# Window attention: AV with the values stationary in 32-column tiles, softmax sums by a block of ones, reciprocals once per strip by DMA

**Profile.** The page is one execution under the profiler, slowest core; times in us unless marked ns, Lnnn a source line. Parts: engine busy times, 40 slices in busy tenths (PEclk is TensorE's granted clock), DMA queues, the critical chain, the costliest instruction groups (busy, mean ns, idle before and its releaser), DMA issues. The chain is left out here.

```text
span 5920.7 us, 245837 instructions
## 1 busy us (share of the span) xinstructions
PE 5770.8 (97%) x97543; PEld 4951.8 (84%) x97543; DVE 4346.4 (73%) x9391; ACT 3443.0 (58%) x6194; POOL 4165.2 (70%) x3630
## 2 busy tenths in 40 slices
PE   7999999999999999999999999999999999899987
PEld 6888888888888888888888888888888888788776
DVE  6888888888888888888888888888888888333333
ACT  4555555655565556555555655555655555455554
POOL 6888888888888888888888888888888888200000
PEclk9999999999999999999999999999999999999999
DMA  2333333333333333333333333333333333699998
GB/s 79 107 101 108 99 107 99 107 102 104 105 101 107 99 107 100 108 100 106 100 107 99 107 100 106 104 102 107 100 107 100 108 99 102 245 414 415 403 369 325
DMA packets 435639, 838.50 MB, mean 142 GB/s; under 512 B 23954, under 2 KB 225666, under 8 KB 435586
## 3 DMA queue, kind: packets, MB, share of 16 engines
q1 hardware_dynamic: 435586, 837.77, 42.2%
HBM read 420.21 MB, written 308.28 MB: 123 GB/s over the span
## 5 line engine op out<-in xcount | busy, mean ns | idle before, releaser
L294 POOL TENSOR_TENSOR lg<-lg,mx 113x784 f32<-113x784 f32 x1024 | 1736.1, 1695 | 862.7 <-DVE mx L604 862.7
L585 DVE TENSOR_TENSOR lg<-s_bank,bias 113x784 f32<-113x784 f32 x1024 | 997.1, 974 | 909.5 <-PE s_bank L379 909.5
L470 ACT ACTIVATE pT<-p_bank 98x784 f32<-98x784 f32 x1024 | 844.2, 824 | 848.9 <-PE p_bank L363 848.9
L395 PE MATMUL p_bank<-va,pT 98*64 98x34 f32 (+1 forms) x32768 | 1146.8, 221 | 3.4 <-ACT pT L470 3.4
L395 PEld LDWEIGHTS p_bank<-va,pT 98*64 98x64 f32 (+1 forms) x32768 | 1031.4, 130 | 141.5 <-ACT pT L470 4.7
L482 ACT ACTIVATE oT<-p_bank 128x196 f32<-128x196 f32 x1024 | 523.5, 511 | 1052.4 <-PE p_bank L408 1052.4
L604 DVE TENSOR_REDUCE mx<-lg 113x16 f32<-113x784 f32 x1024 | 981.1, 958 | 0.1
L363 PE MATMUL p_bank<-identity,lg 113*98 113x113 f32 x8192 | 964.7, 260 | 12.6 <-DVE on L597 11.1
L363 PEld LDWEIGHTS p_bank<-identity,lg 113*98 113x98 f32 x8192 | 822.0, 128 | 36.4 <-issue 12.1
L264 POOL TENSOR_TENSOR rs<-st,minus_half 112x14 f32<-112x14 f32 x260 | 674.1, 2593 | 20.4
L379 PEld LDWEIGHTS s_bank<-kB,qT 32*49 32x49 f32 x32768 | 384.7, 118 | 357.7 <-issue 284.8
(11 more groups left out here) (105 smaller groups left out, 8977.3 us busy)
## 6 DMA issues: line engine op xcount, KB each, us to landing
xr<-x_rec SPq DMA_DIRECT2D x102, 2048.0 KB, 15.8
x_rec<-rec SPq DMA_DIRECT2D x256, 784.0 KB, 4.6
va<-vv SPq DMA_DIRECT2D x1024, 104.1 KB
xs<-in_x SPq DMA_DIRECT2D x256, 392.0 KB, 5.0
rec<-in_x SPq DMA_DIRECT2D x256, 392.0 KB, 3.9
out<-yo SPq DMA_DIRECT2D x98, 1024.0 KB, 11.3
bias_runs<-in_rel_bias SPq DMA_DIRECT2D x14, 18.6 KB
wq_in<-in_w_q SPq DMA_DIRECT2D x1, 64.0 KB
```

The source lines that it names most:

```text
L294: nc.gpsimd.tensor_tensor(lv, lv, mx[d % 2][:, :, None].to_broadcast([QR, NH * GP, N]), ALU.subtract).then_inc(shifted, 1)
L395: mm = nc.tensor.matmul(p_bank[64 * i:64 * i + rows, 0, (g * HP + j) * 2 * VC:(g * HP + j + 1) * 2 * VC], pT[d % 2][:, col:col + rows], va ...
L470: nc.scalar.activation(pT[d % 2][:, :].rearrange("p (w n) -> p w n", n=N), p_bank[0:N2, :, :].rearrange("p g (w n) -> p (g w) n", n=64)[:, ...
L585: nc.vector.tensor_tensor(lg[d][:, :, :, :], s_bank[0:QR, :, 0:GP * N2].rearrange("p j (g e) -> p j g e", g=GP), bias[:, :, None, :].to_br ...
```

**Starting point.**

- time, median of 3 runs: 5923.6 us (5915.64 to 5924.63)
- profiled execution: its time, its span: 5922.46 us, 5920.7 us
- granted TensorE clock, mean: 0.997
- busy share of the span: PE, VectorE, ScalarE, GpSimd: 97%, 73%, 58%, 70%
- DMA, share of 16 engines: 42.2%
- VectorE bias add (line 585), maximum (line 604), one: 974 ns, 958 ns
- GpSimd subtraction (line 294), one: 1695 ns
- ScalarE Exp (line 470), one: 824 ns

**Reference program.**

```python
def _L0_conv_ref(x, w_q, w_k, w_v, w_o, b_o, rel_bias):   # on layernorm(x, eps 1e-6), in 4096 windows
    attn = jnp.einsum('bhnd,bhmd->bhnm', q * HS ** -0.5, k)
    attn = softmax(attn + rel_bias[_rel_index(7)])
    return einsum('bhnm,bhmd->bhnd', attn, v) @ w_o + b_o
x = x + _L0_conv_ref(_ln_c(x), ...)
t = to_tokens(x)
t = t + _L0_ffn_ref(_ln_t(t), ...)   # t @ W, batch norm, then a scan: y = sigmoid(wx + y @ V.T)
```

**Modification.** AV now has the values stationary: for each of four windows and four pairs of heads a 98 by 32 block of `va` (zeros fill the other window of the pair), at column tile 32j, and 49 columns of `pT` moving; the result comes out with channels on partitions, so the second transpose is gone. Four further products with a stationary block of ones (`ones2`) and 196 moving columns give each row's sum, repeated over the 16 channels of its head. ScalarE copies both out (`ou`, `den`). Once per strip SyncE spreads one row per head of `den` over 112 partitions (`dsp`), VectorE takes the reciprocal, SyncE gathers it in 8 rows (`rrow`) and spreads it to 128 partitions (`rden`), and GpSimd multiplies. The statistics go from GpSimd to VectorE but for the power, and `xn` goes from GpSimd to ScalarE. The stages of the output move later by half a strip to a strip. A block of `va` has 32 columns for 17 before. The diff, cut, indented less:

```diff
-SHARED = [("xT", 0, 1, 0, 0), ("xT", 1, 1, 0, 0), ("o", 0, -2, 0, 1), ("o", 1, -2, 0, 1),
-          ("k", 0, 1, 1, 0), ("k", 1, 1, 1, 0), ("x2T", 0, -2, 1, 1), ("x2T", 1, -2, 1, 1),
+SHARED = [("xT", 0, 1, 0, 0), ("xT", 1, 1, 0, 0), ("u", 0, -3, 0, 1), ("u", 1, -3, 0, 1),
+          ("k", 0, 1, 1, 0), ("k", 1, 1, 1, 0), ("o", 0, -2, 1, 1), ("o", 1, -2, 1, 1),
           ("v", 0, 1, 2, 0), ("v", 1, 1, 2, 1),
-          ("q", 0, 1, 3, 0), ("q", 1, 1, 3, 0), ("u", 0, -2, 3, 1), ("u", 1, -2, 3, 1)]
+          ("q", 0, 1, 3, 0), ("q", 1, 1, 3, 0), ("x2T", 0, -2, 3, 1), ("x2T", 1, -2, 3, 1)]
...
-        vv = sb("vv", [N2, 2, NW // 2, HP, VC])
-        va = [sb(f"va{i}", [N2, 2, 2, NW // 2, HP, VC]) for i in range(2)]
-        oT = [sb(f"oT{i}", [C, N, NW]) for i in range(2)]
+        vv = sb("vv", [N2, 2, NW // 2, HP, 2, HS])
+        va = [sb(f"va{i}", [N2, 2, NW // 2, HP, 2, HS]) for i in range(2)]
+        ones2 = sb("ones2", [N2, 2 * HS])
+        ou = [sb(f"ou{i}", [C, ST]) for i in range(2)]
+        den = [sb(f"den{i}", [C, ST]) for i in range(2)]
+        dsp = sb("dsp", [NH * ST // SPC, SPC])
+        rsp = sb("rsp", [NH * ST // SPC, SPC])
+        rrow = sb("rrow", [NH, ST])
+        rden = sb("rden", [C, ST])
...
+    if exists(s - 3):
+        sp.wait_ge(evac["u"], 2 * (s - 2))
+        sp.dma_start(at_strip(x1_rec, s - 3), rec[1 - par][:, :, :]).then_inc(rec_out[1 - par], 16)
     if exists(s - 1):
+        sp.wait_ge(evac["D"], DS * s)
+        sp.dma_start(dsp[:, :],
+                     den[1 - par][0:C:HS, :].rearrange("h (k e) -> h k e", e=SPC)).then_inc(spread_in, 16)
         if exists(s - 3):
             sp.wait_ge(rec_out[1 - par], 16 * nth(half, par, -3))
         sp.dma_start(rec[1 - par][:, :, 0:C], at_strip(x, s - 1)).then_inc(x_kept[1 - par], 16)
+        sp.wait_ge(rsp_ready, s)
+        sp.dma_start(rrow[:, :].rearrange("h (k e) -> h k e", e=SPC),
+                     rsp[:, :]).then_inc(row_in, 16)
+        sp.wait_ge(row_in, 16 * s)
+        sp.dma_start(rden[:, :],
+                     rrow[:, None, :].to_broadcast([NH, HS, ST])).then_inc(rden_in, 16)
     if exists(s + 1):
         sp.wait_ge(evac["v"], 2 * (s + 2))
         for h in range(2):
             for i in range(2):
-                sp.dma_start(va[1 - par][h * N:h * N + N, h, i, :, :, :],
-                             vv[i * N:i * N + N, h, :, :, :]).then_inc(va_in[1 - par], 16)
-    if exists(s - 2):
-        sp.wait_ge(evac["u"], 2 * (s - 1))
-        sp.dma_start(at_strip(x1_rec, s - 2), rec[par][:, :, :]).then_inc(rec_out[par], 16)
...
+        if d == 0 and exists(s - 2):
+            pool.wait_ge(rden_in, 16 * (s - 1))
+            pool.wait_ge(evac["av"], DS * (s - 1))
+            at_least(pool, psum["o"], 2 * (s - 2))
+            nc.gpsimd.tensor_tensor(oT[:, :, :].rearrange("c n w -> c w n"),
+                                    ou[par][:, :].rearrange("c (w n) -> c w n", n=N),
+                                    rden[:, :].rearrange("c (w n) -> c w n", n=N),
+                                    ALU.mult).then_inc(oT_ready, 1)
...
-        if d == 3 and exists(s + 2):
-            pool.wait_ge(rs_ready, s + 3)
-            at_least(pool, psum["xT"], 2 * (s + 2))
-            nc.gpsimd.tensor_tensor(xn[:, :, :], xs[par][:, :, :],
-                                    rs[:, 0, :, None].to_broadcast([PW, WS, C]),
-                                    ALU.mult).then_inc(xn_ready, 1)
+        if d == 3 and (exists(s + 3) or exists(s - 2)):
+            pool.wait_ge(var_ready, s + 4)
+            at_least(pool, xn_ready, min(s + 3, NS) if isinstance(s, int) else s + 3)
+            at_least(pool, evac["u"], 2 * (s - 2))
+            nc.gpsimd.tensor_tensor(rs[:, :, :], tok_var[:, :, :], minus_half[0:PW, :, :],
+                                    ALU.pow).then_inc(rs_ready, 1)
...
-                if g == 0:
-                    at_least(pe, on_ready, b)
-                else:
-                    at_least(pe, evac["ot"], b - 1)
+                at_least(pe, evac["D" if g else "av"], b)
...
+            for w in range(WB):
                 for j in range(HP):
...
+                    col = ((w // 2 * HP + j) * 2 + w % 2) * N
+                    mm = nc.tensor.matmul(p_bank[32 * j:32 * j + 32, 0, N * w:N * w + N],
+                                          vals[:, w % 2, GP * ((d - 2) % 4) + w // 2, j, :, :],
+                                          pT[d % 2][:, col:col + N], start=True, stop=True,
+                                          skip_group_check=True, tile_position=(0, 32 * j))
             mm.then_inc(av_psum, 1)
...
+            for j in range(HP):
+                mm = nc.tensor.matmul(p_bank[32 * j:32 * j + 32, 1, 0:WB * N], ones2[:, :],
+                                      pT[d % 2][:, :].rearrange("p (g j e) -> p g j e", g=GP, j=HP)[:, :, j, :],
+                                      start=True, stop=True, skip_group_check=True,
+                                      tile_position=(0, 32 * j))
+            mm.then_inc(psum["D"], 1)
...
+        if exists(late):
+            batch_cols = slice(WB * N * ((d - 2) % 4), WB * N * ((d - 2) % 4 + 1))
+            act.wait_ge(av_psum, b + 1)
+            if d == 2:
+                at_least(act, oT_ready, s - 1)
+            nc.scalar.activation(ou[par if d >= 2 else 1 - par][:, batch_cols], p_bank[:, 0, 0:WB * N],
+                                 ACT.Copy).then_inc(evac["av"], 1)
+            act.wait_ge(psum["D"], b + 1)
+            if d == 2:
+                at_least(act, spread_in, 16 * (s - 1))
+            nc.scalar.activation(den[par if d >= 2 else 1 - par][:, batch_cols], p_bank[:, 1, 0:WB * N],
+                                 ACT.Copy).then_inc(evac["D"], 1)
+        if d == 0 and exists(s + 2):
+            act.wait_ge(rs_ready, s + 3)
+            at_least(act, psum["xT"], 2 * (s + 2))
+            for t in range(WS):
+                ins = nc.scalar.activation(xn[:, t, :], xs[par][:, t, :], ACT.Copy, scale=rs[:, 0, t:t + 1])
+            ins.then_inc(xn_ready, 1)
...
+    done = 4 * (s + 3)
+    TT = nc.vector.tensor_tensor
+    halves = bn[:, :, :, :].rearrange("p l t (h k) -> p l t h k", h=2)
+    TT(st[0][:, :, :], halves[:, :, :, 0, 1], halves[:, :, :, 1, 1], ALU.subtract).then_inc(st_steps, 1)
+    TT(st[1][:, :, :], halves[:, :, :, 0, 2], halves[:, :, :, 1, 2], ALU.add).then_inc(st_steps, 1)
+    dve.wait_ge(st_steps, done + 1)
+    nc.vector.scalar_tensor_tensor(st[2][:, :, :], st[0][:, :, :], C / 4.0, st[0][:, :, :], ALU.mult,
+                                   ALU.mult).then_inc(st_steps, 1)
+    dve.wait_ge(st_steps, done + 2)
+    TT(st[3][:, :, :], st[1][:, :, :], eps[:, :, :], ALU.add).then_inc(st_steps, 1)
+    dve.wait_ge(st_steps, done + 4)
+    at_least(dve, rs_ready, s + 3)
+    TT(tok_var[:, :, :], st[2][:, :, :], st[3][:, :, :], ALU.add).then_inc(var_ready, 1)
...
-        if d == 1:
-            ln2(s, par)
-        if d == 2 and exists(s - 1):
-            dve.wait_ge(x_kept[1 - par], 16 * nth(half, par, -1))
-            nc.vector.tensor_tensor(rec[1 - par][:, :, 0:C], rec[1 - par][:, :, 0:C],
+        if d == 0 and exists(s - 2):
+            dve.wait_ge(x_kept[par], 16 * nth(half, par, -2))
+            nc.vector.tensor_tensor(rec[par][:, :, 0:C], rec[par][:, :, 0:C],
                                     bo[:, None, :].to_broadcast([PW, WS, C]), ALU.add).then_inc(bo_added, 1)
-        if d >= 2:
-            ln1(half, par, d - 2)
+        if d == 3 and exists(s - 1):
+            dve.wait_ge(spread_in, 16 * s)
+            at_least(dve, row_in, 16 * (s - 1))
+            at_least(dve, rden_in, 16 * (s - 1))
+            at_least(dve, oT_ready, s - 1)
+            nc.vector.reciprocal(rsp[:, :], dsp[:, :]).then_inc(rsp_ready, 1)
...
-            nc.vector.reciprocal(rden[d % 2][:, :], heads[:, :, HS]).then_inc(rden_ready, 1)
...
-            nc.vector.tensor_tensor(on[d % 2][:, :, :].rearrange("p g (e v) -> p (g e) v", v=HS),
-                                    heads[:, :, 0:HS],
-                                    rden[d % 2][:, :, None].to_broadcast([QR, GP * NH, HS]),
-                                    ALU.mult).then_inc(on_ready, 1)
...
             nc.vector.tensor_reduce(mx[d % 2][:, :],
                                     lg[d][:, :, :, :].rearrange("p j g (h m) -> p (j g h) m", m=N),
                                     AX_X, ALU.max).then_inc(max_ready, 1)
+        if d == 0:
+            ln1(half, par, 0, 3)
+        if d == 1:
+            ln1(half, par, 3, WS)
+        if d == 2:
+            ln2(s, par)
+            statistics(s)
```

More of the change, by code:

```diff
@@ L28 @@
 DS = NW // (2 * GP)
-VC = HS + 1
+SPC = ST // 14
+VROW = NW * HP * 2 * HS * 2 // 2
 REC = 2 * C
@@ L100, in phase_a @@
         rec = [sb(f"rec{i}", [PW, WS, REC]) for i in range(2)]
-        bn = [sb(f"bn{i}", [PW, 2, WS, 6]) for i in range(2)]
+        bn = sb("bn", [PW, 2, WS, 6])
         eps = sb("eps", [PW, 2, WS])
-        c32 = sb("c32", [PW, 2, WS])
```

(136 more changed lines are left out.)

**Effect.** Slower: a run takes 72.3% more time than it did.

The changed kernel takes 10203.0 us (10194.2 to 10228.9), 1.723 times the time before (95% interval 1.7195 to 1.7269). The prediction was 6540 us, in a range of 5900 to 7400 us: the direction held, the size did not.

The account below looks back on a forecast made before the run. A loop through SyncE's list was taken to bound phase A: DMAs about 11 us plus VectorE about 10, with rden and va about 22 us a strip; 256 strips at 2.4 us more make 6540 us, range 5900 to 7400.

Parts of the forecast that it names:

- The mechanism: Phase A: a loop through SyncE's list, xs load behind va, rden and rrow, closes around each strip; about 22 us, over 19.6.
- the price of the rden spread: SyncE's DMAs ahead of xs: rden's 392 KB from 8 partitions and larger va can add 1 to 5 us a strip.
- issuing va: DMA part of the loop: SyncE's issue of the four va loads ahead of xs, put at 3.0 us.
- the landing of xs: DMA part of the loop: the xs load from issue to landing, put at 5.0 us.
- the gather: DMA part of the loop: the small gather into rrow, estimated at 2 to 2.5 us.
- the issue of rden: DMA part of the loop: SyncE's issue of the rden load, put at 0.5 us.
- the 21.5 us of the loop: DMA part and VectorE's part together, 21 to 21.5 us a strip, before the 1 to 5 us for rden and va.
- VectorE's part of the loop: VectorE's work from the first statistics of xs to the next reciprocal, put at about 10 us a strip.
- The prediction's rival: Gather and xs land much faster, the loop stays under TensorE's 18.4 us a strip: about 5620 us; chance of faster 0.18.
- the estimate: TensorE's stage per batch: new AV at 0.5 to 0.6 us, products with ones at 0.4 us.

**Why the prediction had the direction right and the size wrong.**

**The mechanism was right, and it is the main cause of the slowdown.** The prediction said that a loop closes around every strip through SyncE's in-order list: the load of the input strip (xs) had come to stand behind the value loads (va), behind the spread of the reciprocals (rden), which wait for VectorE's reciprocal, and VectorE's next statistics wait for that xs load. The trace after shows that loop, and its links add up to 36.6 us a strip, for 19.6 before; 17 us more in 256 strips are 4350 us, against the 4279 us by which the kernel grew. With the xs load issued ahead of the reciprocals' DMAs, and nothing else changed, the time fell from 10203 to 7878 us; with the rows from which rden is read also spread over other partitions, to 5753 us, under the 5924 us before.

**The step that failed: the price of the rden spread.** "The rden spread, 392 KB read from 8 partitions, and va of nearly twice the bytes ... can add 1 to 5 us; I take about 22 us." That step put at about 1 us, and at most at 5, what the slow spread and the larger va would add to 3.0 us for issuing va and 5.0 us for the landing of xs. Both terms came from the kernel before, where nothing slow stood ahead of them. Measured: 10.8 us from the first va issue to the xs issue and 7.1 us from there to the statistics, 10.0 us above those terms. While rden moved, all DMA engines together carried about 50 GB/s, so its 392 KB took some 8 us, and hardly anything of the DMAs issued behind it moved meanwhile. With the 8 source rows 4 partitions apart and nothing else changed, same bytes and same count of DMAs, the first of these stretches took 5.6 us and the second 5.6 us, and the kernel 8375 us instead of 10203. So 6.7 of the 10.0 us lie in where the rows lie, not in their size. The other 3.3 us no run takes apart: rden still takes an estimated 2.6 us then, and a va DMA has 196 KB where it had 104. The two small terms that the prediction gave without a row held: the gather, put at 2 to 2.5 us, took 2.3 us, and the issue of rden, put at 0.5 us, took 0.8 us to the next issue.

The Trainium skill, "SBUF — State Buffer", section "Door 1: The DMA port swizzle", gives four neighbouring partitions one of 16 ports with about 27 GB/s a port: partitions 0 to 7 would reach two ports, 54 GB/s, and rows 4 apart eight, 218 GB/s. This case's 50 GB/s agrees with the first; with the rows 4 apart the trace shows about 150 GB/s while rden moves, three times as much, but clearly under 218, and what binds it there is not shown. By that rule 392 KB would be an estimated 7.4 us; with that on the 21.5 us of the loop the forecast would have been about 29 us a strip, still short of the 36.6 us measured.

**A second step that failed: VectorE's part of the loop.** The prediction took about 10 us of pure work from the first statistics to the reciprocal. Measured: 15.0 us, 9.8 of work and 5.2 of waiting. VectorE waits there for TensorE again, 3.7 us before one bias add and 1.5 us before the next, because TensorE had itself been stopped behind VectorE and started again only after it. The loop goes through two engines, not one. (The prediction's own sum took off 1.7 us for the division that went; the division's reciprocals, 1.03 us a strip in the trace of before, went too, which would make its sum 9.4 us instead of 10.4.) The two steps, about 10 and 5 us, make up the 15 us between the 21.5 us that the prediction added up for the loop before its 1 to 5 us and the 36.6 us measured.

**The clock.** The granted clock was 0.50 (1.2 GHz) in the product for the keys that followed 16 us of idle TensorE, 0.67 on average in the next 4 us, and 1.00 (2.4 GHz) later in the strip; that product took 2.98 us, for 1.50 in the kernel before. It is a consequence: with both repairs the same products ran at a granted clock of 1.00. But it lies inside the loop: from the start of that product to the bias add that waits for TensorE 4.04 us passed, for 2.28 us with both repairs, so an estimated 1.8 of the 5.2 us of waiting are the clock's.

**The other side of the forecast.** The prediction's rival was that TensorE's shorter list would win: 5620 us if the loop stayed short. With both repairs TensorE does bind, at 5753 us. AV with the values stationary, plus the sums, takes 0.82 us a batch where AV and the second transpose took 1.21; the estimate had been 0.9 to 1.0. The Trainium skill, "TensorEngine Tiling (Array Packing)", section "Tiling Modes", says that tiles can execute weight loads and matmuls in parallel. The trace with both repairs agrees: the new AV passes 16 times 49 columns, 784, through four column tiles in 0.38 us to the next product, while the product for the queries takes 1.42 us to the next for twice 392, also 784, over the whole array. Of the 1.56 us a strip gained so, about 0.9 us went into two new waits of TensorE for VectorE's reads of a shared bank. That last reading comes from the trace alone; the reads were not moved in a run of their own.

**What to carry to other kernels.**

When a change puts a DMA with a wait into an in-order issue list, follow what stands behind it in the list, one iteration on: a load that does not depend on the new wait inherits it, and if the wait's own source needs that load, the loop's length is the new period, however idle the engines are. Price a broadcast out of on-chip memory by the partitions that it reads from, and add that time to everything issued behind it. When two such loops exist, removing one shows only the next: here each repair alone left the kernel 33% and 41% slower than before, and both together made it 2.9% faster.

**What the runs showed of the hardware.**

- A DMA of 392 KB that reads 8 rows on partitions 0 to 7 moved about 50 GB/s; with the same rows on partitions 0, 4, ..., 28 the rate was about 150 GB/s, and its result could be used 5.3 us after issue, for 11.5.
- SyncE's own issue of a DMA stretches when the DMAs ahead of it are slow: four issues of va, of the same 196 KB each, took 10.6 us behind the slow rden and 5.0 us behind the faster one.
